# Attention context of four heads: one block of matmuls in the third step of a group, in place of a piece in each of three steps

**Profile.** One profiled execution on the slowest core, in us unless ns is written; L12 is line 12 of the kernel. 1 busy time (PEld: TensorE's weight loads), 2 busy tenths in 40 slices (PEclk: granted clock), 3 DMA queues, 4 the chain that ended last, 5 costly groups with the idle time before them and its releaser, 6 DMA issues. The chain is left out here.

```text
span 1278.7 us, 34286 instructions
## 1 busy us (share of the span) xinstructions
PE 1042.0 (81%) x11086; PEld 714.5 (56%) x11087; DVE 805.4 (63%) x2162; ACT 720.5 (56%) x1484; POOL 518.3 (41%) x532
## 2 busy tenths in 40 slices
PE   1888889898998898886877857999999998889800
PEld 0344455454554454443444535899999997777700
DVE  4687888787886887889877346333333334665334
ACT  1177777676776676764666734555555554445400
POOL 0134244333433343423888870740000007775075
PEclk9999999899998999997999858999999999999955
DMA  3822232123222331221331441321111113333122
GB/s 120 326 79 69 83 101 84 53 79 94 85 69 62 93 102 53 76 78 50 96 120 49 177 130 33 97 76 47 47 45 47 47 46 95 99 108 93 50 66 66
DMA packets 100284, 108.34 MB, mean 85 GB/s; under 512 B 16976, under 2 KB 79440, under 8 KB 100176
## 3 DMA queue, kind: packets, MB, share of 16 engines
q1 hardware_dynamic: 91024, 89.20, 22.9%
q0 software_dynamic: 8192, 16.79, 4.4%
q10 hardware_dynamic: 960, 0.79, 0.2%
HBM read 57.96 MB, written 43.78 MB: 80 GB/s over the span
## 5 line engine op out<-in xcount | busy, mean ns | idle before, releaser
L577 POOL TENSOR_SCALAR_AFFINE_SELECT probs<-probs 128x1024 f32<-128x1024 f32 x128 | 140.7, 1099 | 304.3 <-ACT probs L790 304.1
L790 ACT ACTIVATE probs<-t_bank 128x512 f32<-128x512 f32 x256 | 153.2, 598 | 171.9 <-PE t_bank L650 122.5
L896 DVE TENSOR_REDUCE row_max<-s_bank 128x4 f32<-128x512 f32 x256 | 176.1, 688 | 101.5 <-PE s_bank L655 95.9
L1237 POOL DMA_INDIRECT picks<-y_slots,slot x128 | 123.5, 965 | 280.8 <-DMA y_slots<-y_out 204.6
L650 PE MATMUL t_bank<-arena 51*128 51x128 bf16 (+2 forms) x1792 | 210.5, 248 | 2.7 <-ACT probs L790 1.2
L711 PE MATMUL c_bank<-probs,v_aug 128*16 128x128 f32 (+2 forms) x3584 | 182.9, 330 | 2.2 <-ACT ctx_t L845 2.0
L1382 PEld LDWEIGHTS y_bank<-arena,h_t 128*128 128x128 f32 x1136 | 149.3, 193 | 19.0 <-issue 7.9
L1382 PE MATMUL y_bank<-arena,h_t 128*128 x1136 | 152.4, 278 | 2.7 <-ACT h_t L1337 1.5
L793 ACT ACTIVATE probs<-t_bank 128x512 f32<-128x512 f32 x256 | 152.5, 596 | 0.0
L632 PE MATMUL s_bank<-above,ident 128*128 128x512 bf16 x256 | 104.6, 409 | 58.2 <-DVE row_max L896 29.1
L239 POOL DMA_INDIRECT x_slots<-x,slot x128 | 126.0, 984 | 62.4 <-issue 34.3
(11 more groups left out here) (152 smaller groups left out, 1872.9 us busy)
## 6 DMA issues: line engine op xcount, KB each, us to landing
parts<-part SPq DMA_DIRECT2D x96, 128.0 KB, 2.4
arena<-parts SPq DMA_DIRECT2D x128, 96.0 KB
x_in<-x_slots SPq DMA_DIRECT2D x142, 64.0 KB
y_slots<-y_out SPq DMA_DIRECT2D x142, 64.0 KB
arena<-parts SPq DMA_DIRECT2D x128, 64.0 KB
x_slots<-probs SPq DMA_DIRECT2D x16, 512.0 KB, 5.5
x_t<-in_x_t SPq DMA_DIRECT2D x16, 256.0 KB, 3.8
arena<-parts SPq DMA_DIRECT2D x128, 32.0 KB
```

The source lines that it names most:

```text
L577: pool.affine_select(out=blocks, in_=blocks, compare_op=ALU.is_ge, fill=0.0, base=0, pattern=[[0, PAIR * NT], [1, P]], channel_multiplier= ...
L790: act.activation(diagonal, t_bank[0][:], ACT.Exp, scale=SCALE).then_inc(t_taken[0], 1)
L896: nc.vector.tensor_reduce(row_max[:, half, :, at], s_bank[0][:].rearrange("p (n c) -> p n c", n=NT), AX.X, ALU.max).then_inc(s_taken[0], 1)
```

**Timings so far.**

| what | value |
| --- | --- |
| time, median of 3 (lowest to highest) | 1286.72 us (1286.69 to 1293.16) |
| the profiled execution: own time, span | 1280.42 us, 1278.7 us |
| granted TensorE clock, mean over the span | 0.932 |
| TensorE matmul busy, share of the span | 1042.0 us, 81% |
| VectorE busy | 805.4 us, 63% |
| ScalarE busy | 720.5 us, 56% |
| GpSimd busy | 518.3 us, 41% |
| context matmuls (line 711), busy, idle before them | 182.9 us, 2.2 us |

**Reference program.**

```python
q, k, v = split_heads(x @ Wq + bq), split_heads(x @ Wk + bk), split_heads(x @ Wv + bv)
scores = jnp.einsum('bhqd,bhkd->bhqk', q, k) / math.sqrt(hd)
scores = jnp.where(causal[None, None], scores, -10000.0)
probs = jax.nn.softmax(scores, axis=-1)
ctx = jnp.einsum('bhqk,bhkd->bhqd', probs, v)
x = layernorm(x + (merge_heads(ctx) @ Wo + bo))
...
h = silu(einsum('td,edf->tef', x, w1)) * einsum('td,edf->tef', x, w3)
out = einsum('ted,te->td', einsum('tef,efd->ted', h, w2), combine)   # top 2 of 8
x = layernorm(x + out)
```

**Patch.** The three pieces of `context` are called one behind another in the step with `s % GROUP == 2`; before, piece 0 was called in step 1 of the group, piece 1 in step 2 and piece 2 in step 3. The pieces and their waits are as they were.

```diff
+CONTEXT_STEP, PIECES = 2, 3
...
                 for s in range(H):
                     scores(t, s, 0 if s >= LAG else -1)
-                    if s % GROUP > 0 and t.has(-1):
-                        context(t, s // GROUP, s % GROUP - 1)
+                    if s % GROUP == CONTEXT_STEP and t.has(-1):
+                        for piece in range(PIECES):
+                            context(t, s // GROUP, piece)
```

**Predicted.** Attention was taken as bound by TensorE and VectorE pacing each other through single score buffers. Holes of 9.7 against 7 us a turn, 2.7 us at most, taken as 1.9, times 16 turns added 30 us: 1316 us, range 1284 to 1345.

**Outcome.** Run time went up by 9.2%.

The changed kernel takes 1404.54 us (median of 4, 1402.89 to 1412.43) against 1286.70 us for the kernel before: ratio 1.0922, 95% interval 1.0882 to 1.0963, or 118 us slower. The forecast was 1316 us, at most 1345.

What follows compares the result with a forecast made beforehand.

Steps and rivals of the forecast that it cites:

- the credit of the other steps: Attention, steps without the block: they become VectorE's, with 0.8 us a turn left where q, v and out exceed it.
- nothing runs deeper than one step: Attention score banks, single buffers: a whole context of 2.5 us in one step opens a 1.65 us hole, plus that step's product.
- the twelve other steps would shed their holes: Attention turn: 8.9 us in block steps plus 0.8 us elsewhere gives 9.7 against 7 us, 2.7 us longer at most.
- VectorE's work as an average of 1.86 us a step: VectorE, each attention step: two large reductions of 0.69 and 0.55 us and about 0.6 us for the small ones.
- as other waits overlap: Attention turn: the 2.7 us at most is taken as 1.9 us longer.
- all sixteen turns cost the same: Whole attention stage: 1.9 us a turn times 16 turns, 30 us.
- The way to the other side: Attention: light steps absorb waits for masks, copies and transfers; half a microsecond saved a group, 1255 us; chance of faster 0.08.

**Why the prediction was wrong.**

The direction was right; the size was not: 30 us slower was forecast, a quarter of the 118 us measured.

Attention runs in turns of 16 steps, one head a step. The change puts the context, 2.2 us on TensorE, as a block into steps 2, 6, 10 and 14 of a turn, and takes its pieces out of the steps beside them. A small product may follow in the same step: the k product in step 2, max0 in step 10, the gate product in step 14. max0 turns the row maxima around; ScalarE copies them and sends them on by a transfer, and the scores of step 12 read them.

The changed kernel is slower because the block leaves VectorE without new scores in four steps a turn, and the twelve other steps do not give the time back. Over the whole attention stage the four block steps grew by 90 us, steps 11 to 13 by 37 us, and all others gave back 5 us.

What turned the credit of the other steps into a loss is the product max0 behind the block in step 10, and it is the largest part of what the forecast missed. max0 starts 2.18 us and not 0.66 us after the context, and the transfer of the row maxima reaches step 12 late: TensorE waits for it 3.4 us a turn instead of 1.1. With max0 alone put ahead of the block, all else as changed, the kernel took 1344.3 us, 60 us less. Part of these 60 us are a gain on the kernel before, which waited for the transfer too: steps 11 to 13 were then 24 us shorter than in it, where they had been 37 us longer. The kernel before with nothing but max0 moved a step later took 1349.5 us, 62 us more, with a wait of 4.5 us a turn: a late transfer is dear without any block.

The 58 us that are left are the block in even steps, less what the light steps give back. Moved one step on, to step 3 of each group, which is an odd step and where max0 is early as well, the block cost only 22 us (1309.7 us against 1288.0 for the kernel before beside it).

Step by step:

- That nothing runs deeper than one step, so a block longer than VectorE's backlog opens a hole for the rest of its length: right, and well sized. Forecast were 1.65 us without a product and 2.55 us with the gate; in the trace VectorE idled 1.57 us at a block without a product, and 2.37 and 0.25 us at the one with the gate. In the four block steps the forecast comes to 6.6 us a turn more than before (8.9 us of holes less 2.3 us for the products there), and they grew by 6.4 us, the mean of eleven turns. Part of that is luck: at the block without a product VectorE had 1.3 us of work and not 1.86, and began it 0.14 us behind the block's start and not 0.4 us ahead. The two errors cancel.
- That the twelve other steps would shed their holes, so that 9.7 us stand against about 7 before: this step failed. The credit in it is 3.9 us a turn (7 less the 2.3 us in the block steps, less 0.8 us still left). Measured, the twelve steps grew by 2.6 us a turn (50.30 against 41.26 us for a turn, less the 6.4): steps 11 to 13, around the late transfer, by 3.3 us, and the nine others gave back only 0.7 us. With max0 ahead of the block the twelve steps did give back 2.2 us a turn. The credit rested on VectorE's work as an average of 1.86 us a step. The work is uneven: by their durations 1.5 us in even steps, 2.2 in odd ones, and more where the maxima are split or the output is summed. Step 7, where they are split, lasts 3.56 us before and after; its piece was hidden there and its removal gave nothing. The four blocks fell on the even steps, the light ones.
- That "as other waits overlap" 2.7 us shrink to 1.9: wrong in sign. The waits did not overlap, one of them grew. The sum had no term for work that stands behind the block in TensorE's order, and of the products it counted the time that they hold TensorE, not who waits for their result. This missing term is what putting max0 ahead of the block gave back, 60 us.
- That all sixteen turns cost the same: too high. The first turn and the last three grew by 0.6 to 4.0 us, where the middle ones grew by 9.0.
- The clock was in no term. It fell from 0.96 to 0.83 over 100 to 600 us, and the scores behind the wait of step 12 ran at the lower of its two levels. With filler (matmuls whose result nobody uses) in that wait and nowhere else the kernel took 1385.5 us against 1404.5: 19 us are the clock's there, and they hang on the late transfer. The lower clock stands in step 9 too, which lost a piece of the context and yet lasted 3.9 us before and 4.1 after: the output product in it took 288 ns a matmul before and 441 ns after. That this ate the credit of step 9 is read from these rows; no run took it apart. The Trainium skill, "TensorE: Matmul & The Clock Gate", section "HAM oscillation — how this bites in real kernels", describes a kernel that waits for a transfer in every tile and starts each tile cold; this case's trace agrees, with 0.84 and then 0.50 granted from 460 us on, at the end of a wait of 3.12 us.
- The way to the other side, holes that are waits for masks and copies and that light steps would absorb: it did not happen. The context waited 2.2 us in the whole span before and 0.3 us after, so there was nothing to win. A wait that did exist, for the transfer, was not absorbed by the light step 11 but grew, from 1.1 to 3.4 us a turn; with max0 ahead of the block it went.

The time at the lower clock is no measure of its price. From the mean granted clock of the whole span (2 x (1 - clock) x span) the changed kernel has 2 x 0.137 x 1404.1 = 385 us of it and the one with filler in the wait 2 x 0.101 x 1382.8 = 279 us; the 105 us between them were worth 19 us. The same page of the Trainium skill, section "Terms", puts the penalty at the throttled time multiplied by the share of pulses held back, which would be an estimate of 53 us; the measurement decides. Some of the slow time cost nothing because TensorE had nothing to do in it, as in the microsecond from 461 us on in the changed kernel, with 0.50 granted and TensorE busy for 0.07 us; how much of it was so is not shown. With filler in step 1 of each group as well the clock stood at 0.93, and the kernel took 1402.5 us, as the filler itself then held up steps 1 and 9.

Open is how the 35 us between the block in step 2 with max0 ahead (1344.3 us) and the block in step 3 (1309.7 us) divide between the pair's reduction, the splitting of the maxima, the time of step 11 that a transfer covers anyway, the products that share the block's steps, and the clock in step 9 (0.6 us of the 3.1 us between their turns); no run took these apart.

**What to carry to other kernels.**

Before work is gathered into one block on an engine that takes it in the order of the program, as TensorE did here, list what stands behind the block and follow each result to who waits for it; the place of a product of 0.4 us that starts a transfer was worth 60 us here. Put the start of a long chain ahead of the block: here one line gave back half the loss. Where two engines hand single buffers to each other, cost each step by its own rows and not by an average, and try the long piece beside the partner's heavier steps: here that kernel was 35 us faster, though only argument says that this is why.

**What the hardware showed that was not expected.**

A transfer of 24 KB in two parts took 3.1 to 4.7 us from its issue in ScalarE's queue to the matmul that needed it (417.45 to 420.55, 427.13 to 430.61, 457.72 to 461.93, 438.30 to 442.98 us, in four kernels). And matmuls of no use in a wait made a kernel faster: ten of them, 2.32 us a turn, brought it from 1404.5 to 1385.5 us.
